# A Mamba-2 layer with two feed-forward passes on eight cores: other banks for the scan's exponents, other places and moments for loads

**Profiler page.** The page is one execution under the profiler, slowest core; times in us unless marked ns, Lnnn a source line. Parts: engine busy times, 40 slices in busy tenths (PEclk is TensorE's granted clock), DMA queues, the critical chain, the costliest instruction groups (busy, mean ns, idle before and its releaser), DMA issues.

```text
span 1937.6 us, 25457 instructions; the slowest of 8 cores (1918.8 to 1937.6 us)
## 1 busy us (share of the span) xinstructions
PE 1723.5 (89%) x9522; PEld 825.3 (43%) x9522; DVE 846.0 (44%) x980; ACT 614.4 (32%) x819; POOL 389.4 (20%) x254
## 2 busy tenths in 40 slices
PE   1579897999897888888899983999999999999999
PEld 1235554444443444444344441444444444444443
DVE  4389866799526888884133330221111211111111
ACT  2234774666354565563133320110000111111000
POOL 3540672240124343341000010000000000001221
PEclk9789998999897999999999996999999999999999
DMA  7823230212462222216735229018226621112444
GB/s 159 152 65 99 92 115 33 40 27 71 130 212 87 89 78 78 89 67 153 136 56 121 105 59 149 14 31 228 98 98 124 104 44 16 29 17 74 163 163 141
DMA packets 91986, 184.57 MB, mean 95 GB/s; under 512 B 19566, under 2 KB 49518, under 8 KB 90650
## 3 DMA queue, kind: packets, MB, share of 16 engines
q1 hardware_dynamic: 39210, 126.19, 19.4%
q0 software_dynamic: 50784, 56.49, 18.3%
q10 hardware_dynamic: 1872, 0.27, 0.1%
HBM read 185.21 MB, written 42.73 MB: 118 GB/s over the span
## 4 chain that ended last, share of the span: by engine, by line
PE 58%; DMA 4%; ACT 4%; issue 2%; DVE 1%; POOL 0%; ACTq 0%; DVEq 0%; POOLq 0%; SPq 0%
PE P L1550 32%; PE P L1572 17%; DMA F_w<-w_u 4%; PE P L1167 3%; ACT s_E L1337 1%; PE PS L254 1%; ACT s_x L1366 1%; PE PS L256 1%; DVE s_xn L1266 1%; PE P L1135 1%; ACT s_Hb L1345 1%; PE P L1141 1%; PE PT L1109 1%; PE P L1144 1%; ACT s_xn L1326 1%
## 5 line engine op out<-in xcount | busy, mean ns | idle before, releaser
L1550 PE MATMUL P<-F_x,F_w 128*128 128x512 bf16 (+1 forms) x2944 | 644.6, 382 | 50.9 <-DMA F_w<-w_u 48.1
L1550 PEld LDWEIGHTS P<-F_x,F_w 128*128 128x128 bf16 (+1 forms) x2944 | 288.1, 98 | 400.2 <-issue 62.5
L1643 DVE TENSOR_TENSOR F_h<-F_h,P 128x512 bf16<-128x512 bf16 (+1 forms) x184 | 126.5, 688 | 543.4 <-PE P L1550 511.1
L1604 ACT ACTIVATE F_h<-P 128x512 bf16<-128x512 f32 (+1 forms) x184 | 109.7, 596 | 701.3 <-PE P L1550 701.2
L1572 PE MATMUL P<-F_wd,F_h 128*128 128x512 bf16 x1024 | 226.4, 380 | 0.0
L1653 DVE SCALAR_TENSOR_TENSOR F_io<-P,F_io 128x1024 f32<-128x1024 f32 x32 | 39.2, 1225 | 282.9 <-PE P L1572 282.9
L1572 PEld LDWEIGHTS P<-F_wd,F_h 128*128 128x128 bf16 x1024 | 98.8, 98 | 124.0 <-issue 6.8
L1167 PE MATMUL P<-wout,s_ynT 128*128 128x512 bf16 x512 | 128.8, 382 | 8.5 <-DVE s_xn L1266 8.5
L667 DVE SCALAR_TENSOR_TENSOR acc<-xbc,c_convw,acc 128x1024 bf16<-128x1024 bf16 x108 | 130.6, 1279 | 0.0
L262 DVE TENSOR_TENSOR s_E<-s_E,s_G 128x512 bf16<-128x512 bf16 x128 | 113.3, 904 | 30.6 <-ACT s_E L1337 28.7
L1425 POOL DMA_DIRECT2D F_w<-w_g x11 | 9.7, 878 | 552.3 <-PE P L1550 381.0
(11 more groups left out here) (201 smaller groups left out, 1768.1 us busy)
## 6 DMA issues: line engine op xcount, KB each, us to landing
stg<-x_own SPq DMA_DIRECT2D x32, 512.0 KB, 3.8
F_w<-w_g POOLq DMA_DIRECT2D x10, 1024.0 KB, 12.2
F_w<-w_u POOLq DMA_DIRECT2D x10, 1024.0 KB, 17.5
stg<-x_pre SPq DMA_DIRECT2D x16, 512.0 KB, 5.9
Wx<-w_in POOLq DMA_DIRECT2D x8, 1024.0 KB, 12.3
sz_dram<-zst SPq DMA_DIRECT2D x32, 256.0 KB, 2.5
s_ws<-w_out POOLq DMA_DIRECT2D x16, 512.0 KB, 5.1
s_sz<-sz_dram SPq DMA_DIRECT2D x16, 512.0 KB, 3.3
```

The source lines that it names most:

```text
L1550: mm = e.matmul(pr[0:kw, ts(j, 512)], w[:, o:o + kw], xs, start=(dc == 0), stop=(dc == NDC - 1))
L1604: e.activation(Hh[0:kw, o:o + 512], pairs[u % 3][0:kw, 0:512], AF.Silu, scale=SCL if n == 0 else 1.0).then_inc(f_si, 1)
L1643: e.tensor_tensor(Hh[0:kw, o:o + 512], Hh[0:kw, o:o + 512], pairs[u % 3][0:kw, 512:1024], ALU.mult).then_inc(f_rel, 1)
```

**Old kernel.**

- time, median of 3 runs: 1935.49 us (1932.22 to 2133.85)
- profiled execution, its own time: 1939.11 us
- its span, slowest core (all eight: 1918.8 to 1937.6): 1937.6 us
- TensorE matmul busy: 1723.5 us (89%)
- VectorE, ScalarE, GpSimd busy: 846.0, 614.4, 389.4 us
- chain that ended last: TensorE, DMA, ScalarE: 58%, 4%, 4%

**Computes.**

```python
xn = layernorm(x)
x  = x + layer(xn) + ffn(xn)

def layer(xn):
    h = rmsnorm(xn)
    z, xBC, dt = split(h @ in_proj_w.T)            # 2048, 2304, 32
    x, B, C = split(silu(causal_conv4(xBC)))       # 32 heads x 64, 128, 128
    dt = softplus(dt + dt_bias)
    for t in rows:                                 # the scan, state 64 x 128 per head
        H = H * exp(dt * A) + dt * outer(x, B)
        y = H @ C + D * x
    h = xn + rmsnorm(y * silu(z)) @ out_proj_w.T
    return h + down(silu(gate(rmsnorm(h))) * up(rmsnorm(h)))    # 2752 wide

def ffn(xn):                                       # weights are integers / 127
    return down(silu(gate(xn)) * up(xn))                        # 3072 wide
```

**Modification.**

- `exponents` of the scan: of the eight pieces j of a chunk, 3, 5 and 6 are written to halves of the two z/y banks (`pair`) in place of the bank PS. Pieces 3 and 6 wait until the state sums have been read from those banks, pieces 4 and 7 wait for an Exp further back, and `zz` waits for the Exps that read its banks.
- GpSimd in the scan: the scaling of the state waits for the chunk's first z product, and each half is followed by the weighing of x of the same chunk (before: of the next chunk, behind both halves).
- The scores are put behind z unit 13 in place of 14, VectorE's copies of them ahead of its chain of decays, and two of ScalarE's functions behind unit 12.
- The loads of w_out go through three places in place of two; three of them stand behind the weighing of x.
- In pass 0 the fifth weight group (number 4) is issued ahead of the wait for the normalised rows and of the down weights. Three of the loads of the pass's input wait for first pieces of the weights.

```diff
--- before.py
+++ after.py
@@ -223,7 +223,9 @@
     wout = cv("wout", OFF["R_B"], [128, 16 * DM], BF16)
     zp = cv("s_zp", OFF["R_E"] + 16 * CW * 2, [128, DIN], BF16)
     wst = [cv("s_ws0", rs + 20480, [128, DM], F32),
-           cv("s_ws1", OFF["R_E"] + 16 * CW * 2, [128, DM], F32)]
+           cv("s_ws1", OFF["R_E"] + 16 * CW * 2, [128, DM], F32),
+           cv("s_ws2", rs + 12288, [128, DM], F32)]
+    WSB = [0, 2, 1, 0, 2, 1, 0, 2, 1, 0, 2, 1, 0, 1, 0, 1]
     gam = cv("s_gam", OFF["c_postw"], [128, NCH * NH], F32)
     ssq = cv("s_ssq", OFF["devscr"], [128, 2], F32)
     gs = cv("s_gs", OFF["s_gs"], [128, 4], F32)
@@ -234,16 +236,17 @@
     s_el, s_ex, s_eg, s_xw = sem("s_el"), sem("s_ex"), sem("s_eg"), sem("s_xw")
     p_a, p_w, p_wt, p_g, p_gv = sem("p_a"), sem("p_w"), sem("p_wt"), sem("p_g"), sem("p_gv")
     p_b, p_bv, p_gd = sem("p_b"), sem("p_bv"), sem("p_gd")
-    p_sel, p_dD, s_wl, s_wo = sem("p_sel"), sem("p_dD"), [sem("s_wl0"), sem("s_wl1")], sem("s_wo")
+    p_sel, p_dD, s_wl, s_wo = sem("p_sel"), sem("p_dD"), [sem(f"s_wl{b}") for b in range(3)], sem("s_wo")
     p_rl, s_rl, s_hb = sem("p_rl"), [sem("s_rl0"), sem("s_rl1")], sem("s_hb")
     def xb(f, c):
         o = f * CW + 3 + c * Q
         return xbc[:, o:o + Q]
 
     def wout_load(e, f):
-        if f >= 2:
-            e.wait_ge(s_wo, f - 1)
-        e.dma_start(wst[f % 2][:, :], w_out[ts(f), :]).then_inc(s_wl[f % 2], 16)
+        b = WSB[f]
+        if b in WSB[:f]:
+            e.wait_ge(s_wo, f - WSB[:f][::-1].index(b))
+        e.dma_start(wst[b][:, :], w_out[ts(f), :]).then_inc(s_wl[b], 16)
 
     def lam_rows(e, c, done):
         e.dma_start(bass.AP(Rl[c % 2], 96 * NH * Q, [[NH * Q, 3], [Q, NH], [1, Q]]),
@@ -399,14 +402,16 @@
                 lam_rows(e, c, p_rl)
             e.wait_ge(p_wt, 1)
             wout_load(e, 0)
+            wout_load(e, 1)
             e.wait_ge(p_g, 2)
             e.wait_ge(p_b, 2)
-            for f in range(1, 4):
+            for f in range(2, 13):
                 wout_load(e, f)
             e.wait_ge(p_pd, 2)
+            e.wait_ge(s_wo, 11)
             for a in range(2):
                 x_weigh(e, 0, a)
-            for f in range(4, 16):
+            for f in range(13, 16):
                 wout_load(e, f)
             e.wait_ge(p_gd, 32)
 
@@ -587,8 +592,8 @@
                                           start=(dc == 0), stop=(dc == NDC - 1))
                     mm.then_inc(b_mm, 1)
                     v = g * NTIL + i
-                    if v in (14, 16):
-                        q = (v - 14) // 2
+                    if v in (13, 16):
+                        q = (v - 13) // 3
                         e.wait_ge(b_si, n_sil[(1, 17)])
                         if q:
                             e.wait_ge(p_gv, 1)
@@ -778,6 +783,20 @@
             e.wait_ge(p_v, 5)
             e.tensor_copy(PW[:, 0:TQ], La[:, :]).then_inc(p_v, 1)
             e.tensor_copy(T3[:, 0:TQ], La[:, :]).then_inc(p_v, 1)
+            e.wait_ge(b_si, n_sil[(1, 17)])
+            e.memset(Ll[96:99, :], 1.0).then_inc(p_one, 1)
+            e.tensor_tensor(bass.AP(diagD, 0, [[DIN, 128], [128, 16], [1, 128]]),
+                            bass.AP(c_ident, 0, [[128, 128], [0, 16], [1, 128]]),
+                            bass.AP(c_dcol, 0, [[16, 128], [1, 16], [0, 128]]),
+                            ALU.mult).then_inc(p_dD, 1)
+            e.wait_ge(a_tr, 48)
+
+            def scores_out(q):
+                e.wait_ge(p_b, q + 1)
+                e.tensor_copy(B_tok[:, ts(q, 1024)], PT[:, :]).then_inc(p_bv, 1)
+                e.tensor_copy(G[:, ts(q, 1024)], P1[:, :]).then_inc(p_gv, 1)
+
+            scores_out(0)
             e.wait_ge(p_a, 1)
             e.tensor_tensor(Db[:, :], Db[:, :], La[:, :], ALU.subtract).then_inc(p_v, 1)
             e.wait_ge(p_v, 8)
@@ -804,17 +823,7 @@
             e.tensor_tensor(Db[:, :], Db[:, :], L3[:, TQ:2 * TQ], ALU.subtract).then_inc(p_v, 1)
             e.wait_ge(p_v, 17)
             e.tensor_copy(L3[:, 2 * TQ:3 * TQ], Db[:, :]).then_inc(p_v, 1)
-            e.wait_ge(b_si, n_sil[(1, 17)])
-            e.memset(Ll[96:99, :], 1.0).then_inc(p_one, 1)
-            e.tensor_tensor(bass.AP(diagD, 0, [[DIN, 128], [128, 16], [1, 128]]),
-                            bass.AP(c_ident, 0, [[128, 128], [0, 16], [1, 128]]),
-                            bass.AP(c_dcol, 0, [[16, 128], [1, 16], [0, 128]]),
-                            ALU.mult).then_inc(p_dD, 1)
-            e.wait_ge(a_tr, 48)
-            for q in range(2):
-                e.wait_ge(p_b, q + 1)
-                e.tensor_copy(B_tok[:, ts(q, 1024)], PT[:, :]).then_inc(p_bv, 1)
-                e.tensor_copy(G[:, ts(q, 1024)], P1[:, :]).then_inc(p_gv, 1)
+            scores_out(1)
             for q in range(2):
                 e.wait_ge(o_st[q], 16 * (NTIL // 2))
             for a in range(2):
@@ -828,9 +837,9 @@
                 e.wait_ge(s_xt, a + 1)
                 e.tensor_copy(x_tok[0][:, ts(a, 1024)], PT[:, :]).then_inc(s_xe, 1)
             for f in range(16):
-                e.wait_ge(s_wl[f % 2], 16 * (f // 2 + 1))
+                e.wait_ge(s_wl[WSB[f]], 16 * (WSB[:f].count(WSB[f]) + 1))
                 e.wait_ge(b_mm, UN[(1, "z", f, 1)] + 1)
-                e.tensor_scalar(wout[:, ts(f, DM)], wst[f % 2][:, :], c_ssmcol[:, f:f + 1], None,
+                e.tensor_scalar(wout[:, ts(f, DM)], wst[WSB[f]][:, :], c_ssmcol[:, f:f + 1], None,
                                 ALU.mult).then_inc(s_wo, 1)
                 for j in EB.get(f + 15, ()):
                     decay_scores(e, 0, j)
@@ -1016,11 +1025,12 @@
                     z_weights(3, 2 * v)
                 if v in (2, 5, 8, 10, 12):
                     silu(1, 13 + (2, 5, 8, 10, 12).index(v))
-                if v == 14:
+                if v == 12:
                     e.wait_ge(p_v, 5)
                     e.activation(Db[:, :], Db[:, :], AF.Ln).then_inc(p_a, 1)
                     e.activation(gs[:, :], bass.AP(La, Q - 1, [[TQ, 128], [Q, 4]]),
                                  AF.Exp).then_inc(p_a, 1)
+                if v == 14:
                     e.wait_ge(p_v, 9)
                     e.activation(PW[:, :], PW[:, :], AF.Exp).then_inc(p_w, 1)
                 for j in EB.get(v - 1, ()):
@@ -1059,6 +1069,10 @@
         s_ye, s_tail = sem("s_ye"), sem("s_tail")
         s_sq, s_rs, s_hg = sem("s_sq"), sem("s_rs"), sem("s_hg")
         s_sz, s_xn = [sem("s_sz0"), sem("s_sz1")], [sem("s_xn0"), sem("s_xn1")]
+
+
+        XK = [PS[:, :], PS[:, :], PS[:, :], pair[0][:, 0:512], PS[:, :], pair[0][:, 512:1024],
+              pair[1][:, 0:512], PS[:, :]]
 
         with nc.Block(no_gpsimd_drain=True) as block:
             @block.sync
@@ -1080,9 +1094,9 @@
                         ffn_x(e, xf_dram, 0, f_x2[0])
                     if c == NCH:
                         e.wait_ge(s_y, 2 * NCH)
+                        e.wait_ge(f_w0[0], 32)
                         ffn_x(e, xf_dram, 1, f_x2[1])
                         e.wait_ge(s_sq, NCH)
-                        ffn_x(e, xf_dram, 2, f_x2[2])
                     if c >= 1:
                         q = (c - 1) % 2
                         e.wait_ge(s_tail, c)
@@ -1096,9 +1110,13 @@
                 def el(c, j):
                     if j == 0 and c >= 2:
                         e.wait_ge(s_rl[c % 2], 16 * (c // 2))
-                    if c > 1 or j:
+                    if j in (3, 6):
+                        e.wait_ge(s_hh, 2 * (c - 1) + (1 if j == 3 else 2))
+                    elif j in (4, 7):
+                        e.wait_ge(s_ex, 8 * c + j - 1 - (j == 7))
+                    elif j in (1, 2) or (j == 0 and c > 1):
                         e.wait_ge(s_ex, 8 * c + j)
-                    exponents(e, c, j, PS[:, :])
+                    exponents(e, c, j, XK[j])
 
                 def xt(c, a):
                     if a == 1:
@@ -1123,6 +1141,8 @@
 
                 def zz(c, a):
                     e.wait_ge(s_hb, 2 * c + a + 1)
+                    if c:
+                        e.wait_ge(s_ex, 8 * c + 6 + a)
                     for q in range(2):
                         mm = e.matmul(pair[a][:, ts(q, 512)], xb(17, c),
                                       H_bf[:, (2 * a + q) * 512:(2 * a + q + 1) * 512],
@@ -1300,15 +1320,16 @@
             @block.gpsimd
             def _(e):
                 for c in range(NCH - 1):
+
                     for a in range(2):
                         e.wait_ge(s_hb, 2 * c + a + 1)
+                        e.wait_ge(s_z, 2 * c + 1)
                         e.tensor_tensor(Hst[:, ts(a, 1024)], Hst[:, ts(a, 1024)],
                                         bass.AP(gam, (c // 4) * 128 + 64 * a + c % 4,
                                                 [[NCH * NH, 128], [4, 16], [0, HPD]]),
                                         ALU.mult).then_inc(s_hg, 1)
-                    if c + 2 < NCH:
-                        for a in range(2):
```

(16 more changed lines are left out.)

**Predicted.** After the scan the kernel was taken as bound by TensorE, busy at full clock except where weights or another engine are late. Terms of 62 us plus 8 us in the scan made 70 us: 1865 us, range 1832 to 1893.

**After the run.** Faster: a run takes 2.8% less time than it did.

The changed kernel takes 1875.4 us against 1933.9 us (medians), a ratio of 0.9715 with a 95% interval of 0.9654 to 0.9777: 58.5 us less, by the interval 43 to 67. Each median is over four runs, one of them slow (2133.9 and 2167.0 us); the ratio leaves those two out and includes a fifth run of the changed kernel, 1889.5 us. The profiled execution took 1872.54 us, with a span of 1871.0 us on its slowest core.

A forecast was written before the change was run, and what follows sets the result against it.

The forecast's parts named there:

- the z units: Before the scan: TensorE's 9.3 us wait for the evacuation of the scores goes, less about 2 us of new waits: 7 us.
- the hole before the scan: Of the 9.87 us TensorE hole before the scan, ended by the last w_out pieces, 7 us go.
- the scan: Banks remove most of 36.1 us of waits, nearly cancelled by GpSimd's moved work: 0.5 us a chunk, 8 us in all.
- The fifth weight group: First feed-forward pass: issued earlier, its load is hidden; 42 us, 40 of waiting and 2 of low clock.
- The first weights ahead of the inputs: First weights, put ahead of the inputs in the queues, give 6 us.
- the new waits: About 2 us of new waits on ScalarE, taken off the gain from the evacuation of the scores.
- The way to no gain that was named: Scan: two products held 4.0 us a chunk, 15 chunks lose 60 against 36; half the fifth group's 42 stays: about 1918.

**Why the prediction was right.**

The forecast of 70 us less (1865 us, 1832 to 1893) stands against a measured 58.5 us less, and its range holds the time. By stretches of the two profiled executions (1939.1 and 1872.5 us), on the median core, the gain is 63.5 us. The main cause of the gain was named and sized rightly. Three of the other terms, the z units, the hole before the scan and the scan, were mis-sized.

- The fifth weight group was to give 42 us: TensorE waited 39.8 us for it at a stretch, because its load stood in GpSimd's queue behind the wait for the last normalised rows. This is the main cause of the gain. Moved alone in the kernel before, it gave 38 us of time (1896.5 against 1934.9 us) and shortened the stretch from the first feed-forward matmul to the first down matmul by 41.2 us. The next group did land in time, as was said: with that move alone TensorE waits for no weight load behind the first group.
- The first weights ahead of the inputs were to give 6 us. The same stretch is 349.1 us with the group alone and 343.1 us with the whole change: 6.0 us. In it TensorE's waits for the first pieces of the weights fall from 5.9 us (median core) to at most 0.3 us.
- TensorE's wait for the scores to be read out was to give 7 us, 9.3 less 2 for new waits. From their first matmul to their last the z units took 129.9 us before and 118.0 after, 11.9 less: the new waits did not come, and the low clock, which the sum left out, went with the hole. In the kernel before, 32 projection matmuls took 9.04 us behind that wait, at a granted clock of 0.78, and 7.07 us ahead of it, at 1.00. That the z units end 12.8 us earlier is in part scatter ahead of them: with the weight group alone moved, which changes nothing there, they ended 2.9 us earlier.
- The hole before the scan was to shrink by 7 us. It shrank by 2.6, still ended by the last w_out piece, and it was 1.1 us shorter even with the weight group alone moved. In the timeline the last load waits for a place that an earlier piece holds; that this is the reason was not tested.
- The scan was to give 8 us, 0.5 for each of 16 chunks, as the banks' gain and the cost of moving GpSimd's work were said nearly to cancel. The mechanism was right and the size was not: the whole scan became 0.9 us shorter. Chunk 0 gained 3.7 us, and the rest lost 2.8; the typical chunk went from 20.31 to 20.48 us. Both sides of the trade were measured. TensorE's waits for the Exps (36.1 us) vanished, and a wait for VectorE's scaling of the z products (30.8 us) took most of their place, because VectorE's products of decays and scores for the last two of a chunk's eight pieces (which the prediction calls heads 6 and 7) could not end while GpSimd ran: 2.90 us for the two, against 0.74 with GpSimd idle. With GpSimd's work cut to 64 of 1024 columns the typical chunk fell to 18.33 us and the kernel to 1840.9 us.

The z units gave 5 to 6 us more than forecast, the scan 7 and the hole before it 4 less. That these offset each other in part is luck: by stretches the sum is 6.5 us too high, and without the offset it would be 12 us too high.

The way to no gain that was named, both products held by a full operation of GpSimd each, 4.0 us a chunk, did not come in full: the two took 2.90 us, since the first began only 0.58 us before GpSimd's running operation ended (710.82 + 1.93 - 712.17).

**What to carry to other kernels.**

A load that sits in a queue behind an unrelated wait is read from the profile as a long DMA wait on the busy engine, with the granted clock falling beside it; ask what the queue waited for and issue the load when its buffer comes free. When two engines hold each other up, moving the work of one only chooses which of the other's operations is late: list what stands behind each place before moving it, and price the work at zero once to see what all places cost. A wait that is taken off TensorE pays only if nothing else in the same cycle was waiting under its cover.

**What the runs showed of the hardware.**

- A wait of 2.11 us a chunk at one place left TensorE's granted clock at 1.00 in the scan of the changed kernel (590 to 850 us). With GpSimd's old order and the new banks, 2.57 us at one place went with a clock of 0.93 from 600 to 870 us, and chunks that took 20.31 us at full clock took up to 23.0; but 43 of 112 chunks kept to 20.31 us. The kernel before waits nearly as long in a chunk, but in pieces of 0.23 to 1.10 us, and kept full clock in chunks 2 to 14. So about the same idle time went with a lower clock, in some chunks, where most of it lay in one piece; what exactly makes the clock fall was not tried.
- GpSimd gives little way in return: its operations in the changed kernel's scan take 1.89 to 1.94 us, and 2.08 to 2.11 us where a held product gets in between two of them.
